# Softmax normalisation of a windowed attention: the multiplication on POOL or on VectorE

## The edit

The multiplication of the exponentials with the reciprocal sums moves from VectorE's `normalise` to POOL, as `scale`; VectorE keeps sum and reciprocal. The reciprocals get two buffers and a semaphore of their own, `rc1_ready`. POOL does `scale(0)` between the last rotations, and `scale(t + 1)` in step t, after the inverse root of tile t-1 and ahead of the subtraction of tile t+3.

```diff
-        sm1, rc1 = small[:, 188:204], small[:, 0:16]
+        sm1, rc1 = small[:, 188:204], small[:, 0:32].rearrange("p (r h) -> p r h", r=2)
...
+            def scale(t):
+
+                pool.wait_ge(rc1_ready, t + 1)
+                nc.gpsimd.tensor_tensor(sm[:, t % 3], sm[:, t % 3], each(rc1[:, t % 2], S), ALU.mult).then_inc(p1_ready, 1)
...
             shift(0)
             rotate(4 * HG - 2, to_queries)
             shift(1)
+            scale(0)
             rotate(4 * HG - 1, to_queries)
             shift(2)
             for t in range(NT):
                 if t >= 1:
                     row_inverse_root(t - 1)
+                if t + 1 < NT:
+                    scale(t + 1)
                 if t + 3 < NT:
                     shift(t + 3)
...
             def normalise(t):
                 dve.wait_ge(e1_ready, t + 1)
                 link(nc.vector.reduce_sum(sm1, sm[:, t % 3], AX))
-                link(nc.vector.reciprocal(rc1, sm1))
-                nc.vector.tensor_tensor(sm[:, t % 3], sm[:, t % 3], each(rc1, S), ALU.mult).then_inc(p1_ready, 1)
+                if t >= 2:
+                    dve.wait_ge(p1_ready, t - 1)
+                nc.vector.reciprocal(rc1[:, t % 2], sm1).then_inc(rc1_ready, 1)
```

More of the change, by code:

```diff
@@ L190, in build @@
         q0_ready, k0_summed, bq0_ready, s0_biased = (sem(n) for n in ("q0_ready", "k0_summed", "bq0_ready", "s0_biased"))
-        pT_zero, s1_max = sem("pT_zero"), sem("s1_max")
+        pT_zero, s1_max, rc1_ready = sem("pT_zero"), sem("s1_max"), sem("rc1_ready")
         v0T_ready, s0_ready, s0_shifted, e0_ready = sem("v0T_ready"), sem("s0_ready"), sem("s0_shifted"), sem("e0_ready")
```

## The computation

```python
def _L1_xattn_ref(q, k, v, wq, wk, wv, wo):        # q = layernorm(x), k = v = context
    qh = _rope((q @ wq.T).reshape(b, l, H, DH)).transpose(0, 2, 1, 3)
    kh = _rope((k @ wk.T).reshape(b, l, H, DH)).transpose(0, 2, 1, 3)
    vh = (v @ wv.T).reshape(b, l, H, DH).transpose(0, 2, 1, 3)
    scores = jnp.einsum('bhqd,bhkd->bhqk', qh, kh) * DH ** (-0.5)
    scores = jnp.where(window_mask, scores, -1e+30)
    probs = jax.nn.softmax(scores, axis=-1)
    out = jnp.einsum('bhqk,bhkd->bhqd', probs, vh)
    return out.transpose(0, 2, 1, 3).reshape(b, l, H * DH) @ wo.T
x = x + _L1_xattn_ref(_layernorm(x), ctx, ctx, wq, wk, wv, wo)
# behind it: layernorm of x, routing to one of 8 experts, sort by expert, expert network
```

## Where the time went without the edit

| | before |
|---|---|
| median of 3 runs | 240.87 us |
| the profiled execution's own time | 238.86 us |
| its span in the trace | 236.9 us |
| granted TensorE clock, mean | 0.916 |
| PE busy | 180.7 us (76%) |
| DVE busy | 156.9 us (66%) |
| ACT busy | 98.2 us (41%) |
| POOL busy | 97.6 us (41%) |
| chain that ended last, shares | PE 46%, DVE 21%, DMA 9%, POOL 8%, issue 8%, ACT 5% |

### Profiler output for the unedited kernel

The page is one execution under the profiler, slowest core; times in us unless marked ns, Lnnn a source line. Parts: engine busy times, 40 slices in busy tenths (PEclk is TensorE's granted clock), DMA queues, the critical chain, the costliest instruction groups (busy, mean ns, idle before and its releaser), DMA issues.

```text
span 236.9 us, 6402 instructions
## 1 busy us (share of the span) xinstructions
PE 180.7 (76%) x2559; PEld 127.2 (54%) x2559; DVE 156.9 (66%) x357; ACT 98.2 (41%) x161; POOL 97.6 (41%) x88
## 2 busy tenths in 40 slices
PE   0489767489984967887858899999788512999991
PEld 0454443124532543432444788998677411999990
DVE  2639998854444155879979989998863460566660
ACT  0875701116332220620013486766765102577740
POOL 6810074061440430739993742224402750044444
PEclk9999996759999797999989999999999955799998
DMA  6999991000996003099999100003940222442100
GB/s 214 413 423 420 422 409 80 0 0 3 373 423 268 4 0 113 17 325 252 286 279 257 43 3 3 6 3 94 437 185 3 89 90 78 111 126 61 32 18 7
DMA packets 15708, 37.72 MB, mean 159 GB/s; under 512 B 1328, under 2 KB 12082, under 8 KB 13376
## 3 DMA queue, kind: packets, MB, share of 16 engines
q1 hardware_dynamic: 14816, 35.75, 43.7%
q0 software_dynamic: 864, 1.58, 2.0%
HBM read 27.19 MB, written 10.59 MB: 159 GB/s over the span
## 4 chain that ended last, share of the span: by engine, by line
PE 46%; DVE 21%; DMA 9%; POOL 8%; issue 8%; ACT 5%; SPq 1%; POOLq 1%; DVEq 0%; ACTq 0%
PE ps L1092 6%; PE ps L1100 6%; DMA r<-in_w 5%; PE ps L1032 5%; PE ps L891 3%; PE ps L987 3%; PE ps L978 3%; PE ps L802 3%; PE ps L968 3%; PE ps L908 2%; POOL r L308 2%; POOL r L309 2%; DMA cols<-in_cols 2%; PE ps L901 2%; POOL sorted_x L345 2%
## 5 line engine op out<-in xcount | busy, mean ns | idle before, releaser
L308 POOL TENSOR_TENSOR r<-r 128x512 f32<-128x512 f32 x13 | 16.5, 1273 | 49.2 <-DVE r L552 49.0
L366 POOL DMA_INDIRECT out<-r,token x15 | 14.7, 979 | 25.9 <-DVE token L764 24.4
L334 POOL TENSOR_TENSOR r<-r,small 128x1024 f32<-128x1024 f32 x8 | 15.2, 1902 | 23.0 <-DVE small L659 23.0
L463 ACT COPY r<-ps 64x512 f32<-64x512 f32 x32 | 18.6, 580 | 8.3 <-PE ps L978 7.6
L451 ACT ACTIVATE r<-r 128x1024 f32<-128x1024 f32 x8 | 8.5, 1058 | 28.9 <-POOL r L334 28.9
L620 DVE TENSOR_TENSOR r<-ps,cols 128x512 f32<-128x512 f32 x8 | 5.5, 690 | 20.4 <-PE ps L901 20.4
L802 PE MATMUL ps<-xnT,wq 128*128 128x512 f32 x32 | 16.6, 648 | 2.4 <-DVE r L552 2.4
L968 PE MATMUL ps<-r 32*64 32x64 f32 x1024 | 14.5, 235 | 4.8 <-issue 3.8
L769 DVE TENSOR_TENSOR r<-ps,r 128x512 f32<-128x512 f32 x15 | 10.4, 692 | 11.7 <-PE ps L1092 6.3
L1092 PE MATMUL ps<-r 128*128 128x128 f32 x120 | 17.3, 293 | 1.0 <-ACT r L490 1.0
L551 DVE TENSOR_TENSOR r<-ps,con 128x1024 f32<-128x1024 f32 x13 | 15.9, 1219 | 3.2 <-PE ps L802 2.5
(11 more groups left out here) (177 smaller groups left out, 367.9 us busy)
## 6 DMA issues: line engine op xcount, KB each, us to landing
r<-in_w SPq DMA_DIRECT2D x16, 1024.0 KB, 12.0
sorted_x<-gates SPq DMA_DIRECT2D x1, 8352.5 KB, 33.9
r<-in_fw SPq DMA_DIRECT2D x2, 2048.0 KB, 10.4
r<-sorted_x SPq DMA_DIRECT2D x15, 128.5 KB, 2.0
x<-in_x SPq DMA_DIRECT2D x1, 512.0 KB, 3.6
cxT<-in_ctxT SPq DMA_DIRECT2D x1, 512.0 KB, 4.6
wk<-in_wk SPq DMA_DIRECT2D x1, 512.0 KB, 6.0
wv<-in_wv SPq DMA_DIRECT2D x1, 512.0 KB, 6.7
```

The source lines that it names most:

```text
L308: nc.gpsimd.tensor_tensor(dst(n, 2 * c), rc[r][:, 0], rs[r][:, 1], ALU.subtract)
L463: nc.scalar.copy(pT[64 * u:64 * u + 64].rearrange("p (i h) m -> p i h m", h=2)[:, :, h, 64 * u:64 * u + 64], ps[64 * h:64 * h + 64, 2:4].r ...
```

## A guess before measuring

The prediction took TensorE and VectorE to bind together, with the loop through POOL's multiplication then overtaking TensorE. It summed 240.87 + 2.8 = 243.7 us, the early lead used up, and said 243.5, range 241.3 to 245.0.

## On the chip

Run time went up by 1.3%.

The kernel with the change takes 244.43 us (median of 4 runs, 243.94 to 244.95), the kernel before beside it 240.72 us: ratio 1.0126, 95% interval 1.0064 to 1.0188. By the medians it is slower by 3.7 us, by the ratio by 3.0 us, and the interval allows 1.5 to 4.5 us. A ratio is taken over undisturbed runs alone and a median over all, so that in the experiments the two can differ by half a per cent; the ratio is the one to go by.

What follows compares the result with a forecast made beforehand.

Steps and rivals of the forecast that it cites:

- The main cause: Third to eighth transposes: the loop through the multiplication overtakes TensorE, five steps taking 36.9 us instead of 34.1, 2.8 us more.
- POOL's price: Multiplication of the exponentials: 1.90 us on POOL, as an operation of the same shape and operands takes, 0.68 us longer.
- The relief of VectorE: Last attention's loop: 1.22 us per tile off VectorE shortens nothing ahead of the sums, which wait for residual and TensorE.
- Size of the loop: Transposes through multiplication to the next transposes: 6.66 + 0.72 = 7.38 us per step, against TensorE's 6.93 us.
- The start: First transposes about 1.5 us earlier; POOL's rotation, subtraction and multiplication use up that lead by the third, within 0.3 us.

## Looking back

### Why the prediction was right, and where it missed

The prediction said 243.5 us in a range of 241.3 to 245.0, most likely slower by over 1%. Measured were 244.43 us, ratio 1.0126 (1.0064 to 1.0188): slower, as forecast, and 0.9 us above the forecast. The cause and its price in the loop were right; a lead at the start that was to offset a loss there did not come.

**The main cause.** The multiplication stands in a loop that closes once per tile: transposes of tile t, output projection of tile t-1, its residual, sums and reciprocals of tile t+1, multiplication, transposes of tile t+1. It took 6.73 us where it bound the kernel (transposes at 171.28 and 178.01), just under TensorE's own 6.93 us of work per step. POOL's 1.90 us in place of VectorE's 1.22 made it 7.45 us, over TensorE's. Five steps went from 34.2 to 37.25 us, 3.0 us more; the medians differ by 3.7 us, and the ratio makes 3.0 us. Four runs show that it is the length of the multiplication, and nothing else of the change, that makes these steps longer: with the same work put back on VectorE and the new buffers and semaphore kept, the time was that of before within half a per cent (ratio 1.0006, 0.9957 to 1.0055) and the five steps 34.23 us; with POOL multiplying half the heads only and nobody the others, in 1.04 us, the ratio was 0.9996 and the steps TensorE's 6.93 us, or 6.59 us where TensorE has no scores left; with each engine multiplying half the heads, POOL's half took 1.55 us and the steps 7.11 us, where 7.45 - 1.90 + 1.55 makes 7.10; with POOL out and 0.72 us of useless summing on VectorE, the ratio was 1.0205 and the steps 7.45 us.

**POOL's price: right.** It was read from POOL's subtraction of the same shape, 1.90 us; the multiplication took 1.899 to 1.904 us.

**The relief of VectorE is worth nothing in the loop: right.** VectorE's busy time fell by 8.7 us, but its next work is the residual, which waits for TensorE's projection. Its idle time before the residual grew from 0.45 to 2.3 us per step.

**Size of the loop: slightly low.** The prediction took 6.66 + 0.72 = 7.38 us; 7.45 was measured. The extra of 0.72 us was right (7.45 - 6.73): 0.68 us of POOL's length, and a hand-over from the reciprocal that took 0.07 us to POOL where it had taken 0.02 us on VectorE. The base was low by 0.07 us, since it was read in the chain from 164.62, where the piece of TensorE's work in front ends, while the timeline has these transposes begin at 164.55; from 164.55 to 171.28 and from 171.28 to 178.01 it is 6.73 us. So the slack against TensorE's 6.93 us was 0.20 us and not 0.27. Over five steps that made 2.8 us into 3.0.

**The start: missed.** The prediction had the first transposes 1.5 us earlier, since VectorE's multiplication of tile 0 came out from before them, and that lead used up by the third ones, since POOL then has rotation, subtraction and multiplication to do in turn. The loss was there, the lead was not. In the kernel before, TensorE ended the scores of tile 2 at 130.84 and began the transposes at 131.24, so VectorE held them up by 0.40 us only; the prediction looked at VectorE's queue and not at TensorE's. In the changed kernel's trace they came at 132.40, with no wait for VectorE; the earliest in any trace, with half the heads on POOL and the others left out, came at 130.62. From the first transposes to the third the changed kernel took 13.98 us against 12.53 before, at a granted clock of 1.00 in both: 1.45 us lost, close to the 1.5 us that the prediction had without working it out, so that this agreement is partly luck. About 1.0 us of it lies between the first and the second: POOL's subtraction for tile 2 (1.90 us) stands directly before its multiplication for tile 1 (1.87 us), and both before the second transposes. The other 0.4 us is the step to the third ones, 7.44 instead of 7.01 us, already the longer loop. With tiles 0 and 1 alone on POOL, first to third took 13.21 us, against 12.54 with everything on VectorE; the timed runs of the kernel with tiles 0 and 1 on POOL (ratio 1.0005, 0.996 to 1.0051) are too wide to confirm these 0.7 us. So the sum should have had the loss without a lead of 1.5 us: 3.0 + 1.45 makes 4.5 us in the traces, at the upper end of the measured 1.5 to 4.5 us. The medians differ by only 3.7 us and the ratio makes 3.0 us; what makes up the rest in the timed runs is not shown.

**The profiled difference of 6.3 us in the spans is not all the change's.** At the third transposes the changed kernel was 2.6 us late: the 1.45 us above, and 1.16 us that stood already at the first ones. The last queries and values ahead of these ran at a granted clock of 0.71 from 124 to 132 us, against 0.91 before (four and four matmuls in 3.78 and 2.51 us instead of 3.08 and 1.88). The kernel with all multiplications on VectorE showed 0.64 there and its first transposes at 132.64, so the lower clock doesn't need the change. Why it differs between executions stays open.

### What to carry to other kernels

Before work moves to a slower engine to relieve a busy one, close the loop that the work stands in and compare it with the engine that bounds the step. Here 0.2 us of slack was there for an operation that grew by 0.68 us, and relieving VectorE of 1.22 us per tile bought nothing, because VectorE was waiting inside the same loop. The same holds at the fill of the pipeline: what was to be gained ahead of the first transposes was TensorE's idle time in front of them, 0.40 us, and not the 1.61 us of the multiplication taken out of VectorE's queue. And an operation added to a queue that already holds others is paid with its place: POOL's multiplication of tile 1 had to wait for the subtraction of tile 2, part of the 1.45 us lost there.

### What the runs showed of the hardware

VectorE and POOL operations on SBUF can exclude each other. With VectorE multiplying half of the heads and POOL the other half at once, POOL's half took 1.55 us instead of the 1.04 us that it took alone, and VectorE's row norm behind VectorE's half 1.07 instead of 0.34 us. In the kernel before, VectorE's multiplications of tiles 0 and 1 took 1.61 and 1.69 us instead of 1.22 us; POOL's subtraction ran beside their first 0.5 and 0.6 us. The changed kernel shows it too; VectorE and POOL from 174 us:

```profile
174.42 0.18 DVE L698 TENSOR_REDUCE gates<-small 128x4 f32<-128x32 f32 x1
174.64 1.53 DVE L699 TENSOR_TENSOR gates<-small,gates 128x32 f32<-128x32 f32 x1
176.21 0.19 DVE L700 TENSOR_TENSOR small<-gates,rows 128x32 f32<-128x32 f32 x1
```

```profile
174.22 1.90 POOL L339 TENSOR_TENSOR r<-r,small 128x1024 f32<-128x1024 f32 x1 [0.87 <-DVE small L674]
```

An operation of 0.19 us on 32 elements took 1.53 us and ended at 176.17, when POOL's did at 176.12, while the reduction with one input ahead of it took its 0.18 us beside POOL. The Trainium skill, "SBUF — State Buffer", section "Who interferes with whom", says that VectorE operations with two SBUF inputs, or in a two-port mode, and POOL operations that read SBUF block each other for the whole instruction, and that a reduction doesn't. By that rule, the traces agree. In the changed kernel the held-up operations stand off the path, and POOL's multiplication kept its 1.90 us; beside it VectorE mostly masks scores that come from PSUM, at an unchanged 1.22 us.

POOL was 1.55 times as long as VectorE on this multiplication (1.90 and 1.22 us for 128 x 1024, the second operand broadcast). The Trainium skill, "GPSIMD Engine Reference", section "3.1 Elementwise — side-by-side cycle accounting", gives 1.96 times for an addition of 2048 elements; for this operation the measurement here decides.
